# Half of u's blocks projected two chunks ahead, TensorE's side work dealt out anew, and y taken one unit later

## The edit

Of the four blocks of u of the next chunk, projected in units 6 to 14 before, blocks 2 and 3 stay in units 6 to 9; blocks 0 and 1 are now made one chunk earlier, at the end of the chunk before (units 25 to 28; in chunk 1 units 28 to 31). The projections of x, z and dt for the next chunk move up by four to seven units (x from 16 to 12, dt from 20 and 24 to 16 and 19, the last two z from 28 and 29 to 22). ACT's and DVE's side work moves with them. DVE takes y in unit 17 (and unit 1 of the next chunk) in place of 16 (and 0), behind that unit's scans. Chunks 0 and 1 keep most of the old plan, and chunk 2 starts its side work one unit later. No operation is added or dropped.

```diff
--- before.py
+++ after.py
@@ -67,10 +67,17 @@
 DRIVE_LEAD = 3
 REDUCE_LAG = 2
 SKIP_AT = 5
+TAKE_AT = 1
+HALF_TAPS = (range(0, 2), range(2, 4))
 
 
 def opens_pass(c):
     return c % CHUNKS_PER_SEQ == 0
+
+
+def out_shift(c):
+
+    return 1 if c == 2 else 0
 
 
 def slot_of(c):
@@ -748,23 +755,9 @@
 
             def side(c, i):
 
-                if c > 0:
-                    y = c - 1
-                    if i == 0:
-                        need(pe, z_ready, TB * (c + 1))
-                        transpose_gated(y, 0, SIDE_A)
-                        transpose_gated(y, 1, SIDE_B)
-                    if i == 1:
-                        pe.wait_ge(gt_copied, MI * y + 1)
-                        transpose_gated(y, 2, SIDE_A)
-                    if i == 2:
-                        pe.wait_ge(gt_copied, MI * y + 2)
-                        transpose_gated(y, 3, SIDE_B)
-                    if i == 3:
-                        out_project(y, 0, SIDE_A)
-                    if i == 4:
-                        out_project(y, 1, SIDE_B)
-                else:
+
+                y, x_, x2 = c - 1, c + 1, c + 2
+                if c == 0:
                     if i == 2:
                         pe.wait_ge(dt_ready, PAIRS)
                         project_z(0, 0, SIDE_A)
@@ -773,51 +766,89 @@
                         pe.wait_ge(z_ready, 2)
                         project_z(0, 2, SIDE_A)
                         project_z(0, 3, SIDE_B)
-                if c + 1 < NCH:
-                    x_ = c + 1
-                    if i == 6 and c == 0:
+                    if i == 6:
                         pe.wait_ge(z_ready, TB)
                         transpose_group(3, (SIDE_A, SIDE_B))
-                    if i == 7 and c == 0:
+                    if i == 7:
                         pe.wait_ge(fold_ready, 2)
                         pe.wait_ge(norm_copied, GROUPS)
                         project_u(x_, 0, SIDE_A)
-                    if i == 6 and c > 0:
-                        pe.wait_ge(resid_added, 2 * c - 1)
-                        project_u(x_, 0, SIDE_A, range(0, 2))
-                    if i == 7 and c > 0:
-                        project_u(x_, 0, SIDE_A, range(2, 4))
-                    if i == 8:
-                        need(pe, resid_added, 2 * c)
-                        project_u(x_, 1, SIDE_B, range(0, 2))
-                    if i == 9:
-                        project_u(x_, 1, SIDE_B, range(2, 4))
+                    if i in (8, 9):
+                        project_u(x_, 1, SIDE_B, HALF_TAPS[i - 8])
                     if i == 11:
                         pe.wait_ge(u_ready, MI * x_ + 1)
-                        project_u(x_, 2, SIDE_A, range(0, 2))
-                    if i == 12:
-                        project_u(x_, 2, SIDE_A, range(2, 4))
+                    if i in (11, 12):
+                        project_u(x_, 2, SIDE_A, HALF_TAPS[i - 11])
                     if i == 13:
                         pe.wait_ge(u_ready, MI * x_ + 2)
-                        project_u(x_, 3, SIDE_B, range(0, 2))
-                    if i == 14:
-                        project_u(x_, 3, SIDE_B, range(2, 4))
-                    if i == 16:
+                    if i in (13, 14):
+                        project_u(x_, 3, SIDE_B, HALF_TAPS[i - 13])
+                    at_x = 16
+                else:
+                    j = i - out_shift(c)
+                    if j == 0:
+                        if c == 1 or x_ == NCH:
+                            pe.wait_ge(z_ready, TB * (c + 1))
+                        else:
+                            pe.wait_ge(u_ready, MI * x_ + 2)
+                        transpose_gated(y, 0, SIDE_A)
+                        transpose_gated(y, 1, SIDE_B)
+                    if j == 1:
+                        pe.wait_ge(gt_copied, MI * y + 1)
+                        transpose_gated(y, 2, SIDE_A)
+                    if j == 2:
+                        pe.wait_ge(gt_copied, MI * y + 2)
+                        transpose_gated(y, 3, SIDE_B)
+                    if j == 3:
+                        out_project(y, 0, SIDE_A)
+                    if j == 4:
+                        out_project(y, 1, SIDE_B)
+                if c == 1:
+                    if i == 6:
+                        pe.wait_ge(resid_added, 2 * c - 1)
+                    if i in (6, 7):
+                        project_u(x_, 0, SIDE_A, HALF_TAPS[i - 6])
+                    if i == 8:
+                        pe.wait_ge(resid_added, 2 * c)
+                    if i in (8, 9):
+                        project_u(x_, 1, SIDE_B, HALF_TAPS[i - 8])
+                    if i == 11:
+                        pe.wait_ge(u_ready, MI * x_ + 1)
+                    if i in (11, 12):
+                        project_u(x_, 2, SIDE_A, HALF_TAPS[i - 11])
+                    if i == 13:
+                        pe.wait_ge(u_ready, MI * x_ + 2)
+                    if i in (13, 14):
+                        project_u(x_, 3, SIDE_B, HALF_TAPS[i - 13])
+                    at_x = 16
+                if c > 1 and x_ < NCH:
+                    j = i - out_shift(c)
+                    if j == 6:
+                        pe.wait_ge(resid_added, 2 * c - 1)
+                    if j in (6, 7):
+                        project_u(x_, 2, SIDE_A, HALF_TAPS[j - 6])
+                    if j == 8:
+                        pe.wait_ge(resid_added, 2 * c)
+                    if j in (8, 9):
+                        project_u(x_, 3, SIDE_B, HALF_TAPS[j - 8])
+                    at_x = 12
+                if x_ < NCH:
+                    j = i - at_x
+                    if j == 0:
                         project_x(x_)
-                    if i == 17:
+                    if j == 1:
                         project_z(x_, 0, SIDE_B)
-                    if i == 18:
+                    if j == 2:
                         pe.wait_ge(low_copied, x_ + 1)
                         project_z(x_, 1, SIDE_A)
-                    if i == 20:
+                    if j == 4:
                         pe.wait_ge(z_ready, TB * x_ + 2)
                         project_dt(x_, 0)
-                    if i == 24:
+                    if j == 7:
                         project_dt(x_, 1)
-                    if i == 28:
+                    if j == 10:
                         pe.wait_ge(dt_ready, PAIRS * (x_ + 1))
                         project_z(x_, 2, SIDE_A)
-                    if i == 29:
                         project_z(x_, 3, SIDE_B)
                 else:
                     if i == 16:
@@ -826,6 +857,14 @@
                         lora_second()
                     if i == 22:
                         lora_third()
+                if 0 < c and x2 < NCH:
+                    j = i - (28 if c == 1 else 25)
+                    if j == 0:
+                        pe.wait_ge(z_ready, TB * (x_ + 1))
+                    if j in (0, 1):
+                        project_u(x2, 0, SIDE_A, HALF_TAPS[j])
+                    if j in (2, 3):
+                        project_u(x2, 1, SIDE_B, HALF_TAPS[j - 2])
 
             for c in range(NCH):
                 for i in range(UNITS):
@@ -1121,17 +1161,6 @@
                     if i == 3:
                         deviation(7)
                         exp_tables()
-                    if i == 8:
-                        copy_group(3, 6)
-                if c > 0:
-                    y = c - 1
-                    if i == 2:
-                        copy_gated(y, 0, SIDE_A)
-                        copy_gated(y, 1, SIDE_B)
-                    if i == 4:
-                        copy_gated(y, 2, SIDE_A)
-                        copy_gated(y, 3, SIDE_B)
-                else:
                     if i == 4:
                         silu_z(0, 0, SIDE_A)
                         silu_z(0, 1, SIDE_B)
@@ -1140,33 +1169,59 @@
                         silu_z(0, 2, SIDE_A)
                         silu_z(0, 3, SIDE_B)
                         exp_tables()
-                if c + 1 < NCH:
-                    x_ = c + 1
-                    if i == 12:
+                    if i == 8:
+                        copy_group(3, 6)
+                else:
+                    j = i - out_shift(c)
+                    if c == 2 and i == 1:
                         silu_u(x_, 0, SIDE_A)
                         silu_u(x_, 1, SIDE_B)
                         exp_tables()
-                    if i == 17:
-                        silu_u(x_, 2, SIDE_A)
-                        silu_u(x_, 3, SIDE_B)
-                        exp_tables()
-                    if i == 19:
+                    if j == 2:
+                        copy_gated(y, 0, SIDE_A)
+                        copy_gated(y, 1, SIDE_B)
+                    if j == 4:
+                        copy_gated(y, 2, SIDE_A)
+                        copy_gated(y, 3, SIDE_B)
+                if x_ < NCH:
+                    if c < 2:
+                        if i == 12:
```

(45 more changed lines are left out.)

## What the kernel has to compute

```python
def _mamba(x, in_w, conv_w, conv_b, xproj_w, dt_w, dt_b, A_log, D, out_w):
    xz = jnp.einsum('bld,ed->ble', x, in_w)
    u, z = jnp.split(xz, 2, axis=-1)
    u_c = ...                                   # causal convolution of u, 4 taps, per channel
    u = jax.nn.silu(u_c + conv_b)
    x_dbl = jnp.einsum('bld,ed->ble', u, xproj_w)
    dt = jax.nn.softplus(jnp.einsum('blr,dr->bld', x_dbl[..., :DT_RANK], dt_w) + dt_b)
    Bm, Cm = ...                                # the other columns of x_dbl, 16 states each
    dA = jnp.exp(dt[..., None] * -jnp.exp(A_log))
    dBu = dt[..., None] * Bm[:, :, None, :] * u[..., None]
    def step(h, ins):
        dA_t, dBu_t, C_t = ins
        h = dA_t * h + dBu_t
        return (h, jnp.einsum('bdn,bn->bd', h, C_t))
    h0 = ...
    _, ys = jax.lax.scan(step, h0, ...)         # over the 1024 positions
    y = (jnp.swapaxes(ys, 0, 1) + u * D) * jax.nn.silu(z)
    return jnp.einsum('bld,ed->ble', y, out_w)
```

## Baseline

| what | value |
|---|---|
| time, median of 3 runs (lowest to highest) | 1277.82 us (1264.66 to 1278.63) |
| time of the profiled execution | 1265.39 us |
| its span | 1263.6 us |
| DVE busy | 1007.1 us (80%) |
| PE busy | 1003.1 us (79%) |
| POOL busy | 886.3 us (70%) |
| ACT busy | 639.3 us (51%) |
| chain that ended last | PE 49%, DVE 21%, issue 9%, ACT 7%, POOL 4%, DMA 3% |
| largest lines of that chain | PE L635 (u) 15%, DVE L1380 (scan) 12%, PE L702 (reduce) 11% |

### One profiled run, no edit

One profiled execution on the slowest core, in us unless ns is written; L12 is line 12 of the kernel. 1 busy time (PEld: TensorE's weight loads), 2 busy tenths in 40 slices (PEclk: granted clock), 3 DMA queues, 4 the chain that ended last, 5 costly groups with the idle time before them and its releaser, 6 DMA issues.

```text
span 1263.6 us, 13347 instructions
## 1 busy us (share of the span) xinstructions
PE 1003.1 (79%) x4502; PEld 678.0 (54%) x4502; DVE 1007.1 (80%) x1145; ACT 639.3 (51%) x1033; POOL 886.3 (70%) x418
## 2 busy tenths in 40 slices
PE   6557975996698779859975987797575588989998
PEld 6324544745564555537554645654464475666554
DVE  1868799989988999899799989988999977444231
ACT  2367576457556655654575455557634321323332
POOL 2468889889798999798889989998978923111000
PEclk9967997998799689878987996899776689999999
DMA  7023444454434454343444344443467300000010
GB/s 233 0 86 109 154 145 141 136 160 143 142 133 143 151 157 155 120 162 134 143 151 158 134 139 153 157 159 142 150 204 250 117 9 1 1 1 1 1 34 33
DMA packets 85631, 149.73 MB, mean 118 GB/s; under 512 B 11873, under 2 KB 17719, under 8 KB 85145
## 3 DMA queue, kind: packets, MB, share of 16 engines
q1 hardware_dynamic: 85180, 148.37, 36.0%
q10 hardware_dynamic: 384, 0.52, 0.1%
HBM read 146.24 MB, written 2.62 MB: 118 GB/s over the span
## 4 chain that ended last, share of the span: by engine, by line
PE 49%; DVE 21%; issue 9%; ACT 7%; POOL 4%; DMA 3%; SPq 0%; POOLq 0%; DVEq 0%; ACTq 0%
PE psum L635 15%; DVE psum L1380 12%; PE psum L702 11%; PE psum L966 4%; PE psum L678 4%; PE psum L643 3%; DVE state L1387 3%; DVE state L1380 3%; DMA b_bc<-bc_scratch 3%; PE psum L892 3%; PE psum L868 2%; ACT psum L1077 2%; PE psum L941 2%; PE psum L855 2%; POOL state L537 1%
## 5 line engine op out<-in xcount | busy, mean ns | idle before, releaser
L526 POOL TENSOR_TENSOR state<-dtu,b_bc 128x1024 f32<-128x1024 f32 x256 | 597.9, 2360 | 94.1 <-PE psum L702 94.0
L702 PE MATMUL psum<-ident,state 128*128 128x128 f32 x2048 | 321.5, 317 | 201.7 <-DVE state L1387 193.4
L702 PEld LDWEIGHTS psum<-ident,state 128*128 128x128 f32 x2048 | 282.0, 165 | 297.5 <-DVE state L1387 169.8
L1077 ACT ACTIVATE psum<-dt,a_neg 128x512 f32<-128x512 f32 x512 | 332.6, 682 | 193.9 <-DVE state L1387 158.7
L1380 DVE TENSOR_TENSOR_SCAN psum<-psum,state 128x512 f32<-128x512 f32 x176 | 205.4, 1213 | 21.4 <-ACT psum L1077 16.8
L1387 DVE TENSOR_TENSOR state<-psum,c_bc 128x1024 f32<-128x1024 f32 x176 | 215.5, 1224 | 6.0
L1380 DVE TENSOR_TENSOR_SCAN psum<-psum,carry,state 128x512 f32<-128x512 f32 x176 | 216.0, 1273 | 4.7 <-ACT psum L1077 4.7
L635 PE MATMUL psum<-normT,fold_w 128*128 128x512 f32 x448 | 202.3, 594 | 0.0
L537 POOL TENSOR_TENSOR state<-state,c_bc 128x1024 f32<-128x1024 f32 x80 | 188.7, 2359 | 13.0 <-issue 11.8
L635 PEld LDWEIGHTS psum<-normT,fold_w 128*128 128x128 f32 x448 | 81.0, 191 | 81.7 <-issue 81.7
L1380 DVE TENSOR_TENSOR_SCAN state<-psum,carry,state 128x512 f32<-128x512 f32 x80 | 98.0, 1267 | 4.4 <-ACT psum L1077 4.4
(11 more groups left out here) (128 smaller groups left out, 1131.2 us busy)
## 6 DMA issues: line engine op xcount, KB each, us to landing
b_bc<-bc_scratch SPq DMA_DIRECT2D x256, 256.0 KB, 3.7
c_bc<-bc_scratch SPq DMA_DIRECT2D x256, 256.0 KB, 3.7
w<-in_w SPq DMA_DIRECT2D x2, 1024.0 KB, 8.7
out<-resid SPq DMA_DIRECT2D x8, 256.0 KB, 2.1
conv_bc<-in_f_conv_w SPq DMA_DIRECT2D x1, 1024.0 KB, 8.2
conv_bc<-in_b_conv_w SPq DMA_DIRECT2D x1, 1024.0 KB, 11.8
proj_w<-in_proj_w SPq DMA_DIRECT2D x1, 635.2 KB
ids<-in_ids SPq DMA_DIRECT2D x1, 512.0 KB
```

Of the source, the lines that this page charges most:

```text
L526: pool.tensor_tensor(state[:, n % RING, :, :], dtu_s[slot_of(c)][:, 2 * pair:2 * pair + 2, :], b_bc[:, r, :].unsqueeze(1).to_broadcast([P, ...
L702: mm = pe.matmul(y_block(t, m2), state[:, n % RING, m2, t * P:(t + 1) * P], ident[:, :], is_transpose=True, start=(opens and t % 2 == 0 an ...
L1077: act.activation(banks[:, m2, :], dt_s[slot_of(c)][:, m, :], ACT.Exp, scale=a_neg[:, d, q, m:m + 1]).then_inc(decay_ready, 1)
```

## On the chip

The edit cost 0.88% of the run time.

The changed kernel took 1282.47 us (median of 12 runs, 1279.3 to 1289.7) where the kernel before took 1277.41 us (12 runs, 1264.64 to 1280.23). The ratio over all these runs, and not of the two medians, is 1.0088, with a 95% interval of 1.0054 to 1.0122: the changed kernel is a little slower, and the prediction had 1256 us. The profiled execution took 1284.17 us. The runs of the kernel before fall into two groups, five at 1265 to 1268 us (its traced execution lies there) and seven at 1277 to 1280 us, so the two traces lie 18.8 us apart while the medians lie 5 us apart.

A forecast was written before the change was run, and what follows sets the result against it. TensorE and VectorE take turns at setting the pace; winning DVE's idle time, 3 to 4 us a chunk in six chunks (18 to 24 us) and a little in the last, gives 1277.8 - 22 = 1256 us, range 1236 to 1273 us.

The forecast's parts named there:

- The step that failed: DVE's scans: the 13.1 us of waits for ACT's exponentials stay, as ACT has the same operations.
- The wait before the take: DVE's wait for the last reduce before y, 22.9 us in six takes, should go with the later take, costing nothing.
- the 22 us that the prediction counted for both parts: Whole kernel: 3 to 4 us a chunk in six chunks, 18 to 24 us, and a little in the last.
- the lighter first half of a chunk: TensorE, first halves: four half blocks (13.8 us) leave, about 6 us of x and z come; load drops some 8 us.
- The other side: Second half's end: at low clock moved blocks take twice 13.8 us, projections reach ACT late; time 1278 or 1285 us.

The follow-up runs named there:

- Both mended plans: Old plan, later take, Silu of u's blocks 0 and 1 in unit 13: 1249.0 us; changed kernel with ACT's visits later, chunks 0 to 2 adjusted too: 1249.67 us.

## Afterwards

### Why the prediction was wrong, point by point

**The main cause.** The new deal has ACT come too soon for what TensorE projects, above all for the last two blocks of z: TensorE makes them in unit 22 and ACT comes in unit 24 (28 and 29, and 31, before). ACT, that is ScalarE, takes its work in order, so while it stands at that Silu the exponentials of the next unit, which VectorE's scans need, wait behind it. In chunk 4 of the changed kernel ACT stood 3.66 us at z and the next scan waited 3.45 us; between 250 and 900 us the scans' waits for ACT rose from 18.0 to 53.6 us. With TensorE's program as it is and ACT's three visits moved later by one or two units the kernel took 1256.9 us in place of 1282.5; with the z visit alone moved, 1259.3 us. The other way round, the old plan with the later take went from 1254.4 to 1272.2 us when its z was packed into one unit and ACT came one unit earlier; the packing without the earlier visit did no harm (1251.0 against 1249.0 us, both with ACT's visit to u one unit later as well). The Trainium skill's page "PSUM — Partial Sum Buffer", section "Engine vs sequencer instructions", calls ScalarE's queue strict FIFO; the trace agrees, with no exponential started in those 3.66 us.

**The step that failed.** The prediction said that the scans' waits for ACT's exponentials (13.1 us in the row that it read, 18.0 with a second row) stay, since ACT has the same operations. They rose to 53.6 us. The operations are the same, but the wait does not hang on how much ACT does. It hangs on how many units lie between the unit where TensorE makes a block and the unit where ACT asks for it. ACT works about two units ahead of VectorE and TensorE, because it needs only the PSUM banks of two units ago; so a visit written two units behind its projection comes at about the moment at which TensorE begins it (in chunk 4 ACT was free at 662.43 us and TensorE began z at 664.13). The unit numbers in the diff showed it: 22 and 24.

**One wait made the next.** In chunk 4, when VectorE stopped for that exponential, TensorE had nothing to reduce for 4.96 us, and its granted clock fell behind that gap, from 1.00 (664.10 to 669.40 us) to a mean of 0.61 over the next 7.6 us. The half block of u that follows took 5.47 us on the chain of waits, not 3.44; the early u came late, and ACT stood 4.16 us at it in unit 31. With the z visit moved, the gap was 2.03 us, the clock stayed at 1.00, and ACT found u ready. Over chunks 2 to 5 ACT's stand at the early u fell from 14.0 us to 2.1, all of it in chunk 5, where the clock fell even so. This fits one visit bringing back 23 us when the waits right behind it came to some 15; how the 23 us divide was not measured.

**What was right.** The wait before the take did go: 22.9 to 1.9 us. The later take by itself costs nothing and brought the kernel before from 1276.9 to 1254.4 us, about the 22 us that the prediction counted for both parts. That the number agrees is partly luck: the wait before the take shrank by 13.8 us there (22.9 to 9.1), and the two traced executions lie only 12.6 us apart (spans of 1263.6 and 1251.0 us), so where all of the 22 us come from is not shown. It could not be collected in the new plan, where the take alone was worth at most some 4 us (1286.4 to 1282.5). The likely reason, not tested by itself: a scan that has to wait for ACT anyway gains little from an earlier take.

**What was credited wrongly.** The prediction gave part of its gain to the lighter first half of a chunk. It had TensorE's load there fall by some 8 us; in the traces it fell by 1.6 us in chunk 3 (52.42 to 50.85) and 4.5 in chunk 4 (53.16 to 48.65). The first half of chunk 3 did shrink from 59 to 57 us, but the second half grew from 57 to 60. With ACT's visits mended in both plans, the new deal took 1249.7 and the old one 1249.0 us. The wait before the take was indeed shorter in the new one (2.4 against 15.6 us between 250 and 900 us), but longer waits for ACT and POOL took its place, and no net gain can be measured.

**The other side, as it was written.** The prediction's way to 1278 to 1285 us was the low clock on the moved blocks, with projections late for ACT. The measured 1282.5 us lies in that stretch, and part of the way was seen: of the moved u only the first half block ran slow in chunks 2 to 5 (5.47 us on the chain in chunk 4, less than twice 3.44), and the low clock stood ahead of the late z too. From 642.00 to 661.40 us the clock was 0.52, and the sixteen reduce matmuls ahead of z in chunk 4 took 3.67 us, 1.91 at the full clock. By these rows 1.76 of the 3.66 us that ACT stood there are the low clock's (an estimate). But the prediction had TensorE late just before the next chunk, and it did not set TensorE's projections against the units in which ACT comes. Those decide: with the z visit two units later the reduces ahead of z still took 3.00 us, and ACT did not stand.

**What stays open.** How much ACT would have stood at z with TensorE at its full clock was not tried. Both mended plans end near 1249 us. In the old one VectorE still waits before the take (15.6 us between 250 and 900 us), in the new one for POOL (11.2 us) and for ACT (10.2 us); which of these could be removed was not tried.

### What to carry to other kernels

When side work is moved in a software pipeline, list for each product the step at which it is made and the step at which an in-order engine asks for it, and subtract the lead with which that engine runs ahead; what is left is the real slack. Here taking one unit from it (with z packed) cost 18 us of 1254, and giving two units back brought 23 us of 1282. A consumer that also feeds the critical engine should come late: the three later visits cost less here than they brought, 25 us in all, though VectorE's waits for POOL rose from 2.4 to 12.8 us. Test the parts of a change apart, as a good part can be hidden by a bad one: a step worth 22 us by itself was here inside a kernel that measured 0.9% slower.

### What the runs showed of the hardware

TensorE's granted clock around the gap, in the changed kernel (from ahead of z to the early u in chunk 4; PEclk is the third number from the right, 1.00 for full speed):

```profile
642.00:661.40 19.40, 14.62 (x52) 10.98 (x53) 19.12 (x17) 12.95 (x23) 15.45 (x7) 0.52 0.42 144
661.00:669.00 8.00, 8.00 (x42) 6.04 (x41) 6.29 (x6) 4.28 (x7) 7.15 (x4) 0.86 0.30 102
669.00:674.40 5.40, 0.47 (x5) 0.23 (x3) 3.59 (x4) 3.65 (x7) 5.01 (x3) 0.92 0.36 135
674.40:682.00 7.60, 7.57 (x19) 4.26 (x20) 7.57 (x7) 4.41 (x9) 6.40 (x3) 0.61 0.51 174
682.00:698.00 16.00, 16.00 (x78) 10.14 (x77) 12.27 (x12) 8.00 (x13) 10.59 (x5) 1.00 0.39 131
```

And with the z visit alone moved:

```profile
646.00:654.00 8.00, 8.00 (x43) 6.04 (x42) 7.96 (x8) 4.05 (x9) 7.60 (x5) 0.88 0.35 125
654.00:656.30 2.30, 0.32 (x3) 0.08 (x1) 2.27 (x3) 2.27 (x4) 2.30 (x2) 1.00 0.90 307
656.30:660.70 4.40, 4.35 (x16) 2.40 (x17) 4.37 (x4) 4.03 (x8) 4.40 (x2) 1.00 0.19 66
```

After 4.96 us without a matmul the mean clock of the next 7.6 us was 0.61, so most of them ran at 1.2 GHz and not at 2.4; after a gap of 2.03 us it was 1.00. Eight matmuls of u took 5.47 us in the one case and, by the same kernel's later blocks, 3.44 us at the full clock. So here a wait of 4.96 us for another engine cost TensorE 2.0 us more (5.47 - 3.44) in the work behind it. The other chunks show the same half block behind other gaps: in the changed kernel 5.59 and 5.29 us behind gaps of 4.92 us, but 4.08 behind one of 4.96; with the z visit moved 3.60 us behind gaps of 1.49 and 2.06 us, and 5.30 behind one of 2.51. (These five are durations in the timeline, where the half block at 676.19 has 5.67.) So the length of the gap alone does not give the price. The Trainium skill's page "TensorE: Matmul & The Clock Gate", section "Part 1: The HAM clock gate", says that the low clock is the default and that activity releases it; the trace agrees, with 0.61 behind the gap and 1.00 after those 7.6 us of matmuls.
